# Edge counting in a two-layer graph kernel: 128-wide one-hots, 16-bit turns, first weight products on VectorE

**Trace summary.** One profiled execution on the slowest core, in us unless ns is written; L12 is line 12 of the kernel. 1 busy time (PEld: TensorE's weight loads), 2 busy tenths in 40 slices (PEclk: granted clock), 3 DMA queues, 4 the chain that ended last, 5 costly groups with the idle time before them and its releaser, 6 DMA issues.

```text
span 673.5 us, 8182 instructions
## 1 busy us (share of the span) xinstructions
PE 603.9 (90%) x3002; PEld 516.0 (77%) x3002; DVE 445.5 (66%) x947; ACT 405.9 (60%) x591; POOL 19.6 (3%) x37
## 2 busy tenths in 40 slices
PE   5999989949999939999999999999999989999730
PEld 4787656728999938888888878888888889999630
DVE  6534799877687658886988698968888560202290
ACT  1244565565766698767786878788874464343450
POOL 1000000000000000000000000000000012020200
PEclk9987797568999989999999999999999999999975
DMA  4200000043000070000000000000001100000013
GB/s 143 84 0 1 1 1 0 1 158 123 2 0 1 1 281 1 0 1 1 0 1 1 0 2 1 0 1 1 0 1 64 62 1 1 1 1 1 0 37 115
DMA packets 11722, 18.43 MB, mean 27 GB/s; under 512 B 3379, under 2 KB 5597, under 8 KB 11681
## 3 DMA queue, kind: packets, MB, share of 16 engines
q1 hardware_dynamic: 11681, 17.89, 7.6%
HBM read 15.33 MB, written 2.56 MB: 27 GB/s over the span
## 4 chain that ended last, share of the span: by engine, by line
PE 74%; DVE 8%; issue 8%; ACT 5%; POOL 1%; DMA 1%; POOLq 0%; ACTq 0%; SPq 0%; DVEq 0%
PE ps L1574 12%; PE ps L1576 12%; PE ps L1575 12%; PE ps L1410 6%; PE ps L1549 5%; PE ps L1539 3%; PE ps L1541 3%; PE ps L1540 3%; PE ps L1384 2%; PE ps L419 2%; PE ps L1609 2%; PE ps L1610 2%; DVE covered L432 2%; PE ps L1407 1%; PE ps L1375 1%
## 5 line engine op out<-in xcount | busy, mean ns | idle before, releaser
L1574 PE MATMUL ps<-wh,bh 128*125 128x512 f32 x360 | 148.8, 413 | 10.3 <-DVE wl L1195 7.4
L1576 PE MATMUL ps<-wh,bl 128*125 128x512 f32 x360 | 142.7, 396 | 0.0
L1575 PE MATMUL ps<-wl,bh 128*125 128x512 f32 x360 | 142.3, 395 | 0.0
L1574 PEld LDWEIGHTS ps<-wh,bh 128*125 128x125 f32 x360 | 67.3, 187 | 24.6 <-DVE wl L1195 7.9
L789 ACT ACTIVATE wh<-ps 128x512 fp32r<-128x512 f32 x72 | 43.1, 598 | 69.0 <-PE ps L1576 67.7
L1195 DVE TENSOR_TENSOR wl<-ps,wh 128x512 fp32r<-128x512 f32 x72 | 49.5, 688 | 51.1 <-ACT wh L789 50.9
L1576 PEld LDWEIGHTS ps<-wh,bl 128*125 128x125 f32 x360 | 67.1, 186 | 17.1
L1575 PEld LDWEIGHTS ps<-wl,bh 128*125 128x125 f32 x360 | 67.3, 187 | 13.6
L1410 PE MATMUL ps<-oh_key,oh_src 125*125 125x100 f16 (+11 forms) x324 | 67.2, 334 | 2.7 <-DVE oh_key L992 2.6
L986 DVE TENSOR_SCALAR oh_src<-iota,ec 125x125 f16<-125x125 f16 x170 | 43.5, 256 | 33.7 <-PE ps L1410 33.5
L1410 PEld LDWEIGHTS ps<-oh_key,oh_src 125*125 125x125 f16 x324 | 45.0, 184 | 16.3 <-issue 9.1
(11 more groups left out here) (169 smaller groups left out, 1101.0 us busy)
## 6 DMA issues: line engine op xcount, KB each, us to landing
raw<-in_L_gnn_spline_w SPq DMA_DIRECT2D x4, 2048.0 KB, 10.2
x_f<-in_x SPq DMA_DIRECT2D x1, 2500.0 KB
out<-x_f SPq DMA_DIRECT2D x2, 750.0 KB
w_st<-in_L_gnn_W SPq DMA_DIRECT2D x1, 1024.0 KB, 5.8
base<-in_L_gnn_base_w SPq DMA_DIRECT2D x4, 256.0 KB, 11.2
w1f<-in_L_gnn_W SPq DMA_DIRECT2D x1, 1024.0 KB, 5.2
w2f<-in_L_gnn_W SPq DMA_DIRECT2D x1, 1024.0 KB, 5.2
out<-x_f SPq DMA_DIRECT2D x2, 500.0 KB
```

What stands on the lines that cost most here:

```text
L1574: pe.matmul(o, high, wh[q % 2][:, :], start=start, stop=False)
L1575: pe.matmul(o, high, wl[q % 2][:, :], start=False, stop=False)
L1576: last = pe.matmul(o, low, wh[q % 2][:, :], start=False, stop=stop)
```

**Starting point.**

| What | Value |
|---|---|
| time, median of 3 runs | 675.07 us (668.62 to 677.24) |
| profiled execution, its time | 675.3 us |
| profiled execution, its span | 673.5 us |
| PE busy in the span | 603.9 us, 90% |
| DVE (VectorE) busy | 445.5 us, 66% |
| ACT (ScalarE) busy | 405.9 us, 60% |
| mean granted TensorE clock | 0.926 |

**Reference program.**

```python
HW = x @ W
s, t = HW @ a[:512, 0], HW @ a[512:, 0]
e = leaky_relu(s[row] + t[col], 0.2)
att = softmax of e over the edges with the same row
agg = segment_sum(att[:, None] * x[col], row)
out = silu(agg) @ base_w.T + einsum('nip,oip->no', b_splines(agg), spline_w)
x = layernorm(x + out)
h = segment_sum(x[src], dst) + x
h = batchnorm(relu(h @ W1 + b1) @ W2 + b2) * gamma + beta + x
x = layernorm(x + h)
```

**Change tried.** The stationary one-hots get 128 columns where they had 125 (the last three match nothing), the matmul that opens a bank has a zero operand of 125 rows by 128 columns where it had one row by 125, and the counts land in 128 partitions of PSUM. The chunk windows are clipped at the block's end. Blocks are staged in a new 16-bit tile and turned by a matmul with a 16-bit identity on the moving side. `wa` is made by VectorE: TensorE spreads the two rows of `a` over 128 partitions with two one-row matmuls before the counting, and VectorE multiplies and sums W's tiles with them in eight instructions, after chunks 5 to 12. `a` is loaded as one row in place of two loads of single elements. The side jobs of W leave the list, and with them the banks of the later side jobs alternate from another start. The last block is still staged and turned in fp32.

```diff
-        hi = min(START[k] + WIN, bank_start(b, c) + CB)
+        hi = min(START[k] + WIN, bank_start(b, c) + CB, (b + 1) * P)
...
-W_AT = (4, 6, 8, 10)
...
+             ("stage_h", [P, J, 128], F16)],
...
+        def turn_round_h(pe, bank, r):
+
+            lo, hi = ROUNDS[r]
+            for n, rt in enumerate(range(lo, hi)):
+                last = pe.matmul(ps[:, bank, n * P:(n + 1) * P], stage_h[:, rt, :], ident_h[:, 0:P],
+                                 start=True, stop=True)
+            return last
...
-            for i in range(2):
-                sp.dma_start(a_c[:, :, i], a0[i * F:(i + 1) * F, :].rearrange("(t p) o -> p (t o)", p=128),
-                             allow_slow_non_contiguous=True).then_inc(a_in, 16)
+            sp.dma_start(a_row[:, :], a0.rearrange("n o -> o n")).then_inc(a_in, 16)
...
-            pool.wait_ge(edges_t, 1)
+            pool.memset(stage_h[:, :, BW * CB:], 0.0)
+            pool.wait_ge(consts, 7)
+            pool.tensor_copy(ident_h[:, :], ident[0:P, :]).then_inc(halves, 1)
+            pool.wait_ge(wa_ready, 2 * FT)
             pool.memset(crc[:, :, N:], 0).then_inc(padded, 1)
...
-                copy_stage(act, b % 2).then_inc(fast.staged, 1)
+                act.activation(by_bank(stage_h[:, :, 0:BW * CB]), counts(b % 2), ACT.Copy).then_inc(fast.staged, 1)
...
+            def weight_sum(n):
+
+                i, t = n // FT, n % FT
+                if n == 0:
+                    dve.wait_ge(w_in, 16)
+                    dve.wait_ge(a_wide, 1)
+                at_least(dve, wa_ready, n - 1)
+                dve.tensor_tensor_reduce(out=weighed[:, n % 2, :], in0=w_st[:, t, :], in1=ps[:, 4 + i, :],
+                                         scale=1.0, scalar=0.0, op0=ALU.mult, op1=ALU.add,
+                                         accum_out=wa[:, i, t:t + 1]).then_inc(wa_ready, 1)
+
             def onehot_src(k, slot):
-                dve.tensor_scalar(oh_src[:, slot, 0:P], iota[:, 0:P], ec[:, 0, bass.ds(k, 1)], None, ALU.is_equal)
+                dve.tensor_scalar(oh_src[:, slot, :], iota[:, 0:128], ec[:, 0, bass.ds(k, 1)], None, ALU.is_equal)
...
+                if WEIGH_AT <= k < WEIGH_AT + 2 * FT:
+                    weight_sum(k - WEIGH_AT)
...
+            pe.wait_ge(a_in, 16)
+            for i in range(2):
+                last = pe.matmul(ps[:, 4 + i, :], ones[0:1, :], a_row[0:1, i * F:(i + 1) * F], start=True, stop=True)
+            last.then_inc(a_wide, 1)
...
-                        pe.matmul(ps[0:P, BW * (b % 2) + c, 0:J * CB], nil[0:1, 0:P], iota[0:1, 0:J * CB],
+                        pe.matmul(ps[:, BW * (b % 2) + c, 0:J * CB], nil[:, :], iota[:, 0:J * CB],
                                   start=True, stop=False)
-                    bank = ps[0:P, BW * (b % 2) + c, 0:J * CB].rearrange("p (h d) -> p h d", d=CB)
-                    last = pe.matmul(bank[:, :, at:at + hi - lo], oh_src[:, k % NB, 0:P],
+                    bank = ps[:, BW * (b % 2) + c, 0:J * CB].rearrange("p (h d) -> p h d", d=CB)
+                    last = pe.matmul(bank[:, :, at:at + hi - lo], oh_src[:, k % NB, :],
                                      codes[:, :, lo - START[k]:hi - START[k]],
                                      start=False, stop=k == LAST_CHUNK[b, c])
...
-                if k in W_AT:
-                    t = W_AT.index(k)
-                    if t == 0:
-                        pe.wait_ge(w_in, 16)
-                        pe.wait_ge(edges_ready, 1)
-                    turn_in("w", t)
...
-                        turn_round(pe, side_bank("turn", b, r), r).then_inc(side_ready, 1)
+                        turn_round_h(pe, side_bank("turn", b, r), r).then_inc(side_ready, 1)
```

More of the change, by code:

```diff
@@ L67 @@
 SEGMENTS = ((0, 5), (5, 8), (8, J))
+WEIGH_AT = 5
 LARGEST_AT = ((98, 3), (147, 2))
@@ L106 @@
 SIDES = [use for _, use in sorted(
-    [(k, ("w", t)) for t, k in enumerate(W_AT)] + [(k, ("x", j)) for j, k in enumerate(X_AT)] +
+    [(k, ("x", j)) for j, k in enumerate(X_AT)] +
     [(k, ("turn", b, r)) for b in range(J - 1) for r, k in enumerate(TURN_AT[b])] +
@@ L184, in gnn_kernel @@
         ec = keep("ec", [P, 2, KC], F32)
-        a_c = keep("a_c", [128, FT, 2], F32)
-        nil = keep("nil", [1, 128], F16)
+        nil = keep("nil", [P, 128], F16)
+        ident_h = keep("ident_h", [P, 128], F16)
         st = keep("st", [P, 2, J], F32)
@@ L204, in gnn_kernel @@
         bsc = keep("bsc", [128, FT, 2], F32)
-        (e_i, e_f, crc) = region(
+        (e_i, e_f, a_row, weighed, crc) = region(
             "place_0", 25088,
-            [("e_i", [EROWS, 2, EH * P], I32), ("e_f", [EROWS, 2, EH * P], F32)],
+            [("e_i", [EROWS, 2, EH * P], I32), ("e_f", [EROWS, 2, EH * P], F32),
+             ("a_row", [1, 2 * F], F32), ("weighed", [128, 2, F], F32)],
             [("crc", [P, J, NP], U16)])
-        (oh_src, oh_key, oh_all, stage, iota,
+        (oh_src, oh_key, oh_all, stage, iota, stage_h,
          raw0, base0, raw1, base1, w1h, w1l, w2h, w2l) = region(
@@ L215, in gnn_kernel @@
             [("oh_src", [P, NB, 128], F16), ("oh_key", [P, NB, J * WIN], F16), ("oh_all", [P, CODES], F16),
-             ("stage", [P, J, BW * CB], F32), ("iota", [P, CODES], F16)],
+             ("stage", [P, J, BW * CB], F32), ("iota", [P, CODES], F16),
+             ("stage_h", [P, J, 128], F16)],
             [("raw0", [128, FT, 1024], F32), ("base0", [128, FT, 128], F32),
@@ L295, in gnn_kernel @@
         side_taken = sem("side_taken")
-        wa_summed = sem("wa_summed")
+        a_wide = sem("a_wide")
+        halves = sem("halves")
         wa_ready = sem("wa_ready")
@@ L609, in take_turned_in @@
                 act.wait_ge(side_ready, side(*use) + 1)
-                act.activation(turned_in[:, side(*use) % 2, 0:4 * P if use[0] == "x" else F],
-                               ps[:, side_bank(*use), 0:4 * P if use[0] == "x" else F],
+                act.activation(turned_in[:, side(*use) % 2, 0:FT * P], ps[:, side_bank(*use), 0:FT * P],
                                ACT.Copy).then_inc(side_taken, 1)
@@ L999, in _ @@
                     stray_edges()
+                if WEIGH_AT <= k < WEIGH_AT + 2 * FT:
+                    weight_sum(k - WEIGH_AT)
                 if k == 10:
                     dve.wait_ge(viol_sum, 1)
-                    dve.tensor_scalar(flag[:, :], ps[0:1, 4, 0:1], 1.0, None, ALU.min).then_inc(flag_ready, 1)
+                    dve.tensor_scalar(flag[:, :], ps[0:1, 3, 0:1], 1.0, None, ALU.min).then_inc(flag_ready, 1)
                 if k == T_ROW_AT[0] - 2:
@@ L1372, in turn_in @@
                 side_free(*use)
-                rows, tile = (128, w_st[:, use[1], :]) if use[0] == "w" else (P, x_f[:, use[1], :])
                 for u in range(FT):
-                    last = pe.transpose(ps[:, side_bank(*use), u * rows:(u + 1) * rows],
-                                        tile[:, u * 128:(u + 1) * 128], ident[0:rows, 0:rows])
+                    last = pe.transpose(ps[:, side_bank(*use), u * P:(u + 1) * P],
+                                        x_f[:, use[1], u * 128:(u + 1) * 128], ident[0:P, 0:P])
                 last.then_inc(side_ready, 1)
             def weigh_in(use, out, weights):
-                rows = 128 if use[0] == "w" else P
                 pe.wait_ge(side_taken, side(*use) + 1)
                 for u in range(FT):
-                    last = pe.matmul(out, turned_in[:, side(*use) % 2, u * rows:(u + 1) * rows], weights(u),
+                    last = pe.matmul(out, turned_in[:, side(*use) % 2, u * P:(u + 1) * P], weights(u),
                                      start=u == 0, stop=u == FT - 1)
@@ L1401, in count @@
                         if b == 1:
-                            pe.wait_ge(wa_ready, 1)
+                            pe.wait_ge(wa_ready, 2 * FT)
                             pe.wait_ge(flag_ready, 1)
@@ L1415, in _ @@
             pe.wait_ge(consts, 6)
+            pe.wait_ge(halves, 1)
             for k in range(TIMELINE):
@@ L1420, in _ @@
                     pe.wait_ge(viol_step, 4)
-                    pe.matmul(ps[0:1, 4, 0:1], viol[:, 1:2], ones[0:P, 0:1], start=True, stop=True)\
+                    pe.matmul(ps[0:1, 3, 0:1], viol[:, 1:2], ones[0:P, 0:1], start=True, stop=True)\
                       .then_inc(viol_sum, 1)
-                if k in W_AT:
-                    t = W_AT.index(k)
-                    if t == 0:
-                        pe.wait_ge(w_in, 16)
-                        pe.wait_ge(edges_ready, 1)
-                    turn_in("w", t)
[L1429 to L1435, removed]
                 if k in X_AT:
@@ L1439, in _ @@
                         pe.wait_ge(x_in, 16)
+                        pe.wait_ge(edges_ready, 1)
                     turn_in("x", j)
@@ L1458, in _ @@
                         side_free("turn", b, r)
-                        if k > X_AT[-1] + BEHIND:
+                        if k >= X_AT[-1] + BEHIND:
                             pe.wait_ge(st_ready, 1)
```

**After the run.** The edit saved 2.5% of the run time.

The changed kernel takes 655.36 us (median of 10 runs, 652.39 to 657.12); the kernel before, beside it, 671.80 us (10 runs, 668.44 to 679.51). The ratio is 0.9747, 95% interval 0.9703 to 0.9791: 2.5% faster. Medians, lowest and highest times are over all runs of a kernel; a ratio leaves out the runs more than 1.5% above the fastest of their kernel.

The account below looks back on a forecast made before the run. The prediction took the counting, 12 to about 136 us, as bound alternately by TensorE and VectorE. Savings of about 10, 6 and 6 us on TensorE summed to about 22 us, giving 653 us, range 641 to 668.

Parts of the forecast that it names:

- The limit: Edge counting, 12 to about 136 us: TensorE limits at 18 to 40 and 120 to 140 us, VectorE at 80 to 100.
- Nothing was to be won from 80 to 107 us: Edge counting, 80 to 107 us: nothing is gained there, since VectorE sets the pace.
- The first weights' products leave TensorE: Edge counting: turning and weighing the first weights leaves TensorE, 4.3 + 6.8 us busy, about 10 us of it in series.
- The spreading matmuls go into the opening: Opening, before the counting: two one-row products move where TensorE waits anyway; no separate size given.
- Turns in 16 bits: Block turns in the counting: about 120 ns each for 210, 90 of them save 8 us, some 6 where TensorE paces.
- The rival: TensorE, with less to do, is granted 0.50 for 1.00, matmuls stretch, time stays near 668 us; 0.27 for within 2%.
- The rival's starting point: TensorE in the counting, 18 to 40 us: granted clock 1.00 now, which could drop to 0.50 with less to do.
- Loads of 128 columns: 324 one-hot loads in the counting, 139 ns each: 40 ns shorter if 128 wide, half exposed, 6 us.

**Why the prediction was right, and which of its terms were not.**

The measured time is 655.36 us against 653 predicted. The forecast took 22 us off a median of 675.07; the kernel before had 671.80 beside the changed one. So 16.4 us were won between the medians, and 20.1 between the two profiled executions, of which the one of the kernel before lay 3.5 us above its median. The limit was read rightly: TensorE set the pace in long stretches of the counting, VectorE waited there for it, and the change took work off TensorE. Nothing was to be won from 80 to 107 us, where VectorE paced, and little was: the changed kernel was 13.2 us ahead at the chunk that the kernel before reached at 80.6 us, and 14.7 at the one that it reached at 105.2. It was already 13.3 us ahead at the one reached at 51.8 us, so nothing was won from there to 80 us either, which the forecast hadn't said. **Main cause: with the weights' products off TensorE and its operands wider and taller, VectorE's wait for TensorE in the counting fell from 33.5 to 15.6 us and the softmax stage behind it began at 131.0 us in place of 150.9; with those parts and the 16-bit turns all undone it began at 147.5 us, the kernel took 674.96 us, and the ratio to before was 0.9975 (0.9924 to 1.0027).** After that stage begins nothing changed: 522.6 and 522.4 us remain. How the share that isn't the weights' products' divides between width, height and turns isn't shown.

Term by term:

- *The first weights' products leave TensorE: 10 us.* Right where TensorE sets the pace: moved to VectorE while width, height and turns stayed undone, they brought the stage behind forward by 9.7 us (147.5 to 137.8), and the kernel to 663.5 us. As the last part added they brought 4.7 us (135.7 to 131.0).
- *The spreading matmuls go into the opening, "where TensorE waits anyway".* This step failed: TensorE had a wait there, but they outlasted it. They ran 3.8 us, 7.8 to 11.5 us, and the first counting matmul began at 11.5 us in place of 9.1 (8.6 with the weights back on TensorE). The changed kernel had made up these 2.4 us and 3.8 more by the third matmul that opens a bank (16.2 us in place of 20.0), though VectorE, with its own products, paces the chunks at 1.0 us each from 12 to 20 us.
- *Turns in 16 bits: 8 us, 6 of it on the path.* The largest miss. The size of one was right, 0.42 us for four in place of 0.84 at the lower clock, but the path gained nothing that shows: with fp32 turns put back the kernel took 654.89 us, and the stage behind began 1.9 us earlier. The rival had named a way, a lower clock for a TensorE with less to do: from 31 us to the first maximum (72 and 75 us) the granted clock was 0.81 with 16-bit turns and 0.92 with fp32 turns, for the same 261 matmuls. That fits the rival for this term, though the cause of the lower clock wasn't isolated; for the whole it didn't come true. Over 8 to 140 us the granted clock stood at 0.79 both before and after.
- *The rival's starting point, a granted clock of 1.00 from 18 to 40 us.* The row says so, but the array ran at the lower level there: the 420-column matmul that opens a bank took 0.60 us until 36.6 us and 0.39 at 42.9 us. So TensorE had no higher clock to lose in that stretch; after, the same step up came by 25.2 us. At the fifth such matmul (23.0 us after, 29.5 before) both kernels were still at the lower level, and the changed one was already 6.5 us ahead.
- *Loads of 128 columns: 40 ns each, half exposed, 6 us.* The 40 ns, for which the forecast had no row, came out at 45 (139 to 94 ns a load, and 137 with the width put back); half exposed was not right: with the width put back the kernel took 656.72 us and the stage behind began 1.1 us later, and of that VectorE's own one-hots, 254 ns each at 125 columns and 244 at 128, can be the larger part. The Trainium skill, "TensorE: Matmul & The Clock Gate", section "Weight-path perf modes", says that fast weight load is on when 128 weights of a type other than FP32 are loaded. The trace agrees: 125 columns in 16 bits load in 137 ns, 128 in 94.
- *Not in the sum: the height of the opening operand.* From its start to that of the next matmul it took 0.53 us before and 0.35 after at 1.2 GHz, 0.32 and 0.18 at 2.4, thirty times: some 5 us of TensorE's time. With one row put back alone, the kernel took 657.32 us and the stage behind began 1.9 us later, with the clock coming up by 32.9 us in place of 25.2.
- *Not in the sum: windows clipped at the block's end.* Nine counting matmuls fewer and blocks ready one chunk earlier. With nothing else of the change at work the measured time is not clear of that before (674.96 us beside 675.11). One profile has the stage behind 3.4 us earlier, but 2.9 of them come after 109 us, where that execution was granted 0.79 and 1.00 (110 to 115 and 115 to 120 us) and that of the kernel before 0.50, so they aren't shown to be the clipping's.
- *The terms were added.* They don't add. Undone one by one the four parts (products, width, turns, height) give back 5.8 us together, undone at once 16.5. The likely reason, argued from the waits: once TensorE falls below VectorE's pace, or its chunk 32 meets the load of x at 28.5 us, what else is taken off it is worth nothing there. That the forecast came near the measured time is partly luck: 12 us stood in it for turns and loads that brought nearly nothing as last parts, against the height that wasn't counted, and the kernel before ran 3.3 us faster than the median it started from.

**What to carry to other kernels.**

When several cuts fall on one engine, don't add them: lay their sum against the wait of the next engine in line, here VectorE's 33.5 us, and expect the last of them to be nearly free to leave out (here three of four moved the time by 2 us or less). To price a part of a change, measure it both ways, alone and as the only one undone: the weights' products gave 9.7 us and 4.7 us. Give stationary operands in 16 bits the full 128 columns where three columns of padding buy a load of 94 ns in place of 137, even if that won about 1 us here, and don't open a bank with a one-row matmul when the next operand has full height.

**What the runs showed of the hardware.**

- The height of an operand tells in the weight load of its neighbour. At 1.2 GHz a 420-column 16-bit matmul of 125 rows by 128 columns was followed by the next after 0.35 us, one of one row by 128 after 0.46 us, one row by 125 after 0.53 us. At 2.4 GHz the three were 0.18, 0.28 and 0.32 us. The next operand's load started with the full-height matmul (20.67 us) but 0.46 us behind the one-row matmul's start (20.82 against 20.36 us).
- The granted clock in the records doesn't always tell the clock at which the array runs. Up to 41 us the windows of the kernel before show 1.00, yet its opening matmul took 0.60 us until 36.6 us and 0.39 from 42.9 us; after, it took 0.56 us until 23.0 us and 0.34 from 25.2 us, under 1.00 as well. With fp32 turns put back, the records do show the lower level there: 0.54 from 20 to 25 us, with the same 0.56 us for the opening matmul. A repeated matmul of fixed size is the better gauge in the first tens of microseconds. The Trainium skill, "TensorE: Matmul & The Clock Gate", section "Seeing it yourself", warns that clock events in traces have been seen to be unreliable; the trace agrees, by these durations.
- Dearer fp32 turns went with a higher clock (0.92 against 0.81) and no loss of time. The turns were busy 20.9 us with fp32 and 14.0 with 16 bits, the same 315 counting matmuls 57.1 and 62.4 us: what the shorter turns saved on TensorE came back as slower matmuls beside them. That the turns caused the clock isn't shown.
- VectorE's comparison that makes a one-hot was no dearer with three columns more: in the eight kernels it took 244 to 248 ns in the mean for 128 columns of 16 bits and 254 to 258 for 125.
